# Second graph convolution of a four-layer GNN kernel: one fp32 product over the neighbours becomes three products of split operands, with new turns for the late stages

**Profile.** How to read it: one execution, slowest core, us unless ns; L and a number is a source line. 1 busy time by engine, 2 the same in 40 slices (tenths; PEclk the granted TensorE clock), 3 DMA queues, 4 the chain that set the end, 5 groups by cost and what they waited for, 6 DMA issues and landing times.

```text
span 570.5 us, 9638 instructions
## 1 busy us (share of the span) xinstructions
PE 549.5 (96%) x2927; PEld 432.0 (76%) x2927; DVE 462.0 (81%) x1322; ACT 442.6 (78%) x918; POOL 162.2 (28%) x268
## 2 busy tenths in 40 slices
PE   5998999999999999999999999999989999999995
PEld 4654344888886788888888888887667878787884
DVE  6998687899768999898888777896577878778785
ACT  4998895999878878788768656576669787888883
POOL 3442403233730000000000002042456565664530
PEclk9999999999999999999999999999999999999996
DMA  7400000120000000000000000000000000000101
GB/s 239 141 2 1 1 1 1 30 120 2 2 1 0 1 1 2 0 1 1 2 0 1 1 1 2 0 1 1 1 0 21 20 28 30 18 20 20 57 26 68
DMA packets 5666, 12.30 MB, mean 22 GB/s; under 512 B 752, under 2 KB 1392, under 8 KB 5488
## 3 DMA queue, kind: packets, MB, share of 16 engines
q1 hardware_dynamic: 4896, 10.49, 5.2%
q10 hardware_dynamic: 720, 1.20, 0.6%
HBM read 7.49 MB, written 4.19 MB: 20 GB/s over the span
## 4 chain that ended last, share of the span: by engine, by line
PE 51%; DVE 8%; ACT 3%; issue 2%; POOL 1%; DVEq 0%; ACTq 0%; POOLq 0%
PE PS L1248 18%; PE PS L1257 12%; PE PS L1014 6%; PE PS L1021 4%; PE PS L1213 3%; PE PS L1189 2%; PE PS L1172 2%; PE PS L1157 2%; PE PS L1155 2%; DVE gates L992 1%; DVE ig L974 1%; DVE tstats L459 1%; PE PS L1199 1%; DVE cell L976 1%; POOL norm L485 1%
## 5 line engine op out<-in xcount | busy, mean ns | idle before, releaser
L727 ACT ACTIVATE gates<-PS,gate_bias 128x512 f32<-128x512 f32 (+1 forms) x230 | 145.6, 673 | 31.8 <-PE PS L1257 24.0
L1248 PE MATMUL PS<-h_hi,w 128*128 128x512 f32 (+1 forms) x460 | 145.4, 385 | 0.5 <-ACT gates L727 0.4
L1248 PEld LDWEIGHTS PS<-h_hi,w 128*128 128x128 f32 x460 | 86.4, 188 | 17.7 <-issue 1.2
L1248 PE MATMUL PS<-h_lo,w 128*128 128x512 f32 (+1 forms) x230 | 88.1, 383 | 0.0
L1257 PE MATMUL PS<-s_hi,w 128*128 128x512 f32 (+1 forms) x256 | 82.4, 383 | 1.0 <-DVE s_lo L996 0.8
L568 POOL TENSOR_TENSOR early<-h_hi,h_lo 128x512 f32<-128x512 f32 (+1 forms) x17 | 21.4, 1266 | 198.9 <-DVE h_lo L996 195.4
L459 DVE BATCH_NORM_STATS2 tstats<-X 128x6 f32<-128x128 f32 x256 | 55.8, 280 | 5.7 <-DMA X<-in_x 4.8
L992 DVE TENSOR_TENSOR gates<-gates 128x512 f32<-128x512 f32 (+1 forms) x66 | 44.2, 669 | 14.2 <-ACT gates L742 13.7
L1257 PEld LDWEIGHTS PS<-s_hi,w 128*128 128x128 f32 x256 | 48.1, 188 | 9.9 <-DVE s_lo L996 2.4
L441 ACT ACTIVATE st<-X,norm 128x128 f32<-128x128 f32 x114 | 48.1, 507 | 6.7 <-POOL norm L505 6.6
L742 ACT ACTIVATE gates<-cell 128x512 f32<-128x512 f32 (+1 forms) x50 | 30.6, 611 | 27.9 <-DVE cell L979 27.9
(11 more groups left out here) (134 smaller groups left out, 1148.6 us busy)
## 6 DMA issues: line engine op xcount, KB each, us to landing
X<-in_x SPq DMA_DIRECT2D x16, 256.0 KB, 4.0
out<-X SPq DMA_DIRECT2D x15, 256.0 KB, 2.0
raw_w<-in_lstm SPq DMA_DIRECT2D x1, 2048.0 KB, 7.6
mats<-in_mats ACTq DMA_DIRECT2D x1, 640.0 KB, 9.2
out<-X SPq DMA_DIRECT2D x2, 128.0 KB, 1.7
graph<-in_graph ACTq DMA_DIRECT2D x1, 192.0 KB, 4.2
rows<-in_rows ACTq DMA_DIRECT2D x1, 192.0 KB, 8.2
mats<-in_mats ACTq DMA_DIRECT2D x1, 128.0 KB, 4.7
```

Of the source, the lines that this page charges most:

```text
L727: nc.scalar.activation(gates[:, n % 2, gate, 0:width(p)], bank(gate, n, p), func, bias=gate_bias[:, col:col + 1]).then_inc(s(name + "_done ...
L1248: last = mm(bank(gate, n, p), wt[:, p - 1, gate, :], windows((h_hi, h_lo)[part], p, j, half, u), start=k == 0, stop=k == 2 and j == 0)
```

**Timings so far.**

| what | value |
|---|---|
| time, median of 3 runs | 570.25 us (570.02 to 571.42) |
| the profiled execution: its time, its span | 572.29 us, 570.5 us |
| mean granted TensorE clock | 0.991 |
| PE busy | 549.5 us, 96% |
| PEld busy | 432.0 us, 76% |
| DVE busy | 462.0 us, 81% |
| ACT busy | 442.6 us, 78% |
| POOL busy | 162.2 us, 28% |

**Reference program.**

```python
h = jnp.maximum(_layernorm(x, axis=-1), 0.0)
x = x + _L0_gnn_ref(...)      # aggregate, two dense layers with batch norm
h = jnp.maximum(_layernorm(x, axis=-1), 0.0)
x = x + _L1_gnn_ref(...)      # two graph convolutions, then LSTMs over windows of 1 to 4 nodes
h = jnp.maximum(_layernorm(x, axis=-1), 0.0)
x = x + _L2_gnn_ref(h, adj, ...)
h = jnp.maximum(_layernorm(x, axis=-1), 0.0)
x = x + _L3_gnn_ref(h, adj, ...)   # masked attention of one head

def _L2_gnn_ref(x, adj, w1_loop, w1_neigh, b1, w2_loop, w2_neigh, b2):
    def _graph_conv(x, adj, w_loop, w_neigh, b):
        loop = jnp.einsum('bnd,dh->bnh', x, w_loop)
        neigh = jnp.einsum('nm,bmh->bnh', adj, jnp.einsum('bnd,dh->bnh', x, w_neigh))
        return loop + neigh + b
    h = jax.nn.relu(_graph_conv(x, adj, w1_loop, w1_neigh, b1))
    h = jax.nn.relu(_graph_conv(h, adj, w2_loop, w2_neigh, b2))
    return (x + h) * 0.5
```

**Modification.** The adjacency is split once by GpSimd into `at_hi` and `at_lo` (float32r). ScalarE's copy of `neigh2` is now written as float32r (`n2_hi`), and a new VectorE stage `low2` subtracts it from the PSUM bank into `n2_lo`. In `conv2` the fp32 product gives way to three: high by high, low by high, and, behind a wait for the lower part, high by low. The bank of `neigh2` is free only when `low2` has read it. The lags and the order of the stages in a turn change on all four engines, and so do the closing lists, which now begin earlier (on TensorE at `neigh1.10`).

```diff
--- before.py
+++ after.py
...
-LATE_PE = ((0, "back"), (1, "l2_turn"), (2, "neigh2"), (4, "scores"), (1, "neigh1"), (5, "turn_probs"),
-           (2, "conv2"), (5, "attend"), (3, "l3_turn"), (1, "conv1"), (3, "values"))
-LATE_ACT = ((1, "neigh1"), (0, "l2_norm"), (3, "l3_ht"), (1, "conv1"), (4, "exponent"), (0, "l2_ht"),
-            (1, "neigh2"), (4, "probs_t"), (2, "l3_norm"))
-LATE_DVE = ((4, "values"), (0, "back"), (0, "stats_in"), (4, "scores"), (5, "inverse_sum"), (4, "row_max"),
-            (2, "conv2"), (2, "stats"), (5, "result"))
-LATE_POOL = ((3, "add_half"), (0, "gather"), (4, "l3_params"), (1, "l2_params"))
+LATE_PE = ((2, "neigh1"), (6, "turn_probs"), (3, "conv2"), (4, "l3_turn"), (2, "conv1"), (4, "values"), (0,
+            "back"), (6, "attend"), (1, "l2_turn"), (2, "neigh2"), (4, "scores"))
+LATE_ACT = ((3, "l3_ht"), (0, "l2_norm"), (1, "conv1"), (4, "exponent"), (0, "l2_ht"), (1, "neigh2"), (2,
+            "l3_norm"), (4, "probs_t"), (0, "neigh1"))
+LATE_DVE = ((4, "conv2"), (4, "stats"), (5, "values"), (7, "inverse_sum"), (1, "back"), (7, "result"), (1,
+            "stats_in"), (5, "scores"), (3, "low2"), (5, "row_max"))
+LATE_POOL = ((7, "add_half"), (4, "gather"), (6, "l2_params"), (8, "l3_params"))
...
 CLOSING_PE = pieces_of("""
-l2_turn.11 back.12 scores.8 neigh2.10 turn_probs.7 neigh1.11 back.13 conv2.10 l3_turn.9 conv1.11 values.9
-back.14 attend.7 l2_turn.12 neigh2.11 l3_turn.10 scores.9 neigh1.12 turn_probs.8 conv1.12 values.10 conv2.11
-l2_turn.13 scores.10 back.15 neigh2.12 neigh1.13 conv1.13 conv2.12 turn_probs.9 neigh2.13 l3_turn.11 attend.8
-l2_turn.14 values.11 conv2.13 scores.11 l3_turn.12 neigh1.14 turn_probs.10 conv1.14 attend.9 l2_turn.15
-back.16 values.12 attend.10 turn_probs.11 neigh2.14 scores.12 l3_turn.13 neigh1.15 conv2.14 values.13 conv1.15
-l2_turn.16 scores.13 neigh1.16 neigh2.15 conv1.16 conv2.15 attend.11 neigh2.16 l3_turn.14 turn_probs.12
-conv2.16 values.14 attend.12 l3_turn.15 scores.14 turn_probs.13 values.15 attend.13 l3_turn.16 scores.15
-values.16 turn_probs.14 scores.16 attend.14 turn_probs.15 attend.15 turn_probs.16 attend.16
+neigh1.10 turn_probs.6 conv2.9 l3_turn.8 conv1.10 values.8 back.12 attend.6 l2_turn.11 neigh2.10 scores.8
+neigh1.11 turn_probs.7 conv2.10 l3_turn.9 conv1.11 values.9 back.13 attend.7 l2_turn.12 neigh2.11 scores.9
+neigh1.12 turn_probs.8 conv2.11 l3_turn.10 conv1.12 values.10 back.14 attend.8 l2_turn.13 neigh2.12 scores.10
+neigh1.13 turn_probs.9 conv2.12 l3_turn.11 conv1.13 values.11 back.15 attend.9 l2_turn.14 neigh2.13 scores.11
+neigh1.14 turn_probs.10 conv2.13 l3_turn.12 conv1.14 values.12 back.16 attend.10 l2_turn.15 neigh2.14
+scores.12 neigh1.15 turn_probs.11 conv2.14 l3_turn.13 conv1.15 values.13 attend.11 l2_turn.16 neigh2.15
+scores.13 neigh1.16 turn_probs.12 conv2.15 l3_turn.14 conv1.16 values.14 attend.12 neigh2.16 scores.14
+turn_probs.13 conv2.16 l3_turn.15 values.15 attend.13 scores.15 turn_probs.14 l3_turn.16 values.16 attend.14
+scores.16 turn_probs.15 attend.15 turn_probs.16 attend.16
 """)
...
+        at_hi = sb("at_hi", [P, P], F32R)
+        at_lo = sb("at_lo", [P, P], F32R)
...
-            early = sb("early", [P, 6, 2, GC], scope=zone)
+            early = sb("early", [P, 5, 2, GC], scope=zone)
+            n2_hi = sb("n2_hi", [P, 2, GC], F32R, scope=zone)
+            n2_lo = sb("n2_lo", [P, 2, GC], F32R, scope=zone)
...
+            nc.gpsimd.tensor_copy(at_hi[:], AT).then_inc(s("at_split"), 1)
+            pool.wait_ge(s("at_split"), 1)
+            nc.gpsimd.tensor_tensor(at_lo[:], AT, at_hi[:].bitcast(F32), ALU.subtract)
...
-                "neigh2": copied("neigh2", early[:, L2_N2], "l2_n2", "l2_c2", "l2_n2e"),
+                "neigh2": copied("neigh2", n2_hi, "l2_n2", "l2_c2", "l2_n2e"),
...
+            def low2(g, par):
+
+                dve.wait_ge(s("l2_n2e"), g + 1)
+                past(dve, s("l2_c2"), g - 1)
+                nc.vector.tensor_tensor(n2_lo[:, par, 0:width_of(g)], PS[:, BANK["neigh2"], 0:width_of(g)],
+                                        n2_hi[:, par, 0:width_of(g)].bitcast(F32), ALU.subtract).then_inc(s("l2_n2l"), 1)
...
             def l2_n2(g, par):
                 pe.wait_ge(s("l2_r"), g + 1)
-                past(pe, s("l2_n2e"), g)
+                past(pe, s("l2_n2l"), g)
                 past(pe, s("l3_we"), taken("neigh2", "values", g))
                 per_token_tile(BANK["neigh2"], early[:, L2_R, par, 0:width_of(g)], mats[:, M_N2, :]).then_inc(s("l2_n2"), 1)
 
             def l2_c2(g, par):
                 pe.wait_ge(s("l2_n2e"), g + 1)
                 past(pe, s("l2_x"), g)
+                sums = PS[:, BANK["conv2"], 0:width_of(g)]
                 per_token_tile(BANK["conv2"], early[:, L2_R, par, 0:width_of(g)], mats[:, M_L2, :])
-                mm(tiles(PS[:, BANK["conv2"], 0:width_of(g)]), ones_bf[:], repeated(c2_rows[:], LATE_TILES[g]), start=False, stop=False,
-                   skip_group_check=True)
-                mm(PS[:, BANK["conv2"], 0:width_of(g)], AT, early[:, L2_N2, par, 0:width_of(g)], start=False, stop=True,
-                   skip_group_check=True).then_inc(s("l2_c2"), 1)
+                mm(tiles(sums), ones_bf[:], repeated(c2_rows[:], LATE_TILES[g]), start=False, stop=False, skip_group_check=True)
+                for at in (at_hi, at_lo):
+                    mm(sums, at[:], n2_hi[:, par, 0:width_of(g)], start=False, stop=False, skip_group_check=True)
+                pe.wait_ge(s("l2_n2l"), g + 1)
+                mm(sums, at_hi[:], n2_lo[:, par, 0:width_of(g)], start=False, stop=True, skip_group_check=True).then_inc(s("l2_c2"), 1)
...
-                past(pe, s("l2_n2e"), taken("values", "neigh2", g))
+                past(pe, s("l2_n2l"), taken("values", "neigh2", g))
...
```

More of the change, by code:

```diff
@@ L185 @@
+turn_probs.13 conv2.16 l3_turn.15 values.15 attend.13 scores.15 turn_probs.14 l3_turn.16 values.16 attend.14
+scores.16 turn_probs.15 attend.15 turn_probs.16 attend.16
 """)
 CLOSING_ACT = pieces_of("""
-exponent.8 neigh1.11 l3_ht.9 l2_norm.12 conv1.11 l3_norm.10 l2_ht.12 l3_ht.10 neigh1.12 neigh2.11 probs_t.8
-l2_norm.13 conv1.12 l2_norm.14 l2_ht.13 exponent.9 neigh1.13 neigh2.12 conv1.13 l3_norm.11 probs_t.9 l3_ht.11
-neigh2.13 l3_norm.12 l2_ht.14 exponent.10 neigh1.14 l2_norm.15 l3_ht.12 probs_t.10 conv1.14 exponent.11
@@ L190 @@
-l2_ht.15 l3_norm.13 probs_t.11 neigh2.14 neigh1.15 l2_norm.16 l3_ht.13 exponent.12 conv1.15 l2_ht.16 neigh1.16
-neigh2.15 conv1.16 l3_norm.14 neigh2.16 l3_ht.14 probs_t.12 l3_norm.15 exponent.13 l3_ht.15 probs_t.13
-l3_norm.16 l3_ht.16 exponent.14 exponent.15 probs_t.14 probs_t.15 exponent.16 probs_t.16
+l3_ht.9 l2_norm.12 conv1.11 exponent.8 l2_ht.12 neigh2.11 l3_norm.10 probs_t.8 neigh1.12 l3_ht.10 l2_norm.13
+conv1.12 exponent.9 l2_ht.13 neigh2.12 l3_norm.11 probs_t.9 neigh1.13 l3_ht.11 l2_norm.14 conv1.13 exponent.10
@@ L193 @@
+l2_ht.14 neigh2.13 l3_norm.12 probs_t.10 neigh1.14 l3_ht.12 l2_norm.15 conv1.14 exponent.11 l2_ht.15 neigh2.14
+l3_norm.13 probs_t.11 neigh1.15 l3_ht.13 l2_norm.16 conv1.15 exponent.12 l2_ht.16 neigh2.15 l3_norm.14
+probs_t.12 neigh1.16 l3_ht.14 conv1.16 exponent.13 neigh2.16 l3_norm.15 probs_t.13 l3_ht.15 exponent.14
+l3_norm.16 probs_t.14 l3_ht.16 exponent.15 probs_t.15 exponent.16 probs_t.16
 """)
 CLOSING_DVE = pieces_of("""
-values.8 back.12 inverse_sum.7 scores.8 row_max.8 back.13 stats_in.12 conv2.10 stats.10 values.9 back.14
@@ L196 @@
[L196 to L200, removed]
@@ L201 @@
-row_max.15 inverse_sum.14 result.13 scores.16 inverse_sum.15 row_max.16 result.14 inverse_sum.16 result.15
-result.16
+conv2.8 stats.8 values.7 inverse_sum.5 back.11 result.5 stats_in.11 scores.7 low2.9 row_max.7 conv2.9 stats.9
+values.8 inverse_sum.6 back.12 result.6 stats_in.12 scores.8 low2.10 row_max.8 conv2.10 stats.10 values.9
+inverse_sum.7 back.13 result.7 stats_in.13 scores.9 low2.11 row_max.9 conv2.11 stats.11 values.10
+inverse_sum.8 back.14 result.8 stats_in.14 scores.10 low2.12 row_max.10 conv2.12 stats.12 values.11
@@ new lines @@
+inverse_sum.9 back.15 result.9 stats_in.15 scores.11 low2.13 row_max.11 conv2.13 stats.13 values.12
+inverse_sum.10 back.16 result.10 stats_in.16 scores.12 low2.14 row_max.12 conv2.14 stats.14 values.13
+inverse_sum.11 result.11 scores.13 low2.15 row_max.13 conv2.15 stats.15 values.14 inverse_sum.12 result.12
+scores.14 low2.16 row_max.14 conv2.16 stats.16 values.15 inverse_sum.13 result.13 scores.15 row_max.15
+values.16 inverse_sum.14 result.14 scores.16 row_max.16 inverse_sum.15 result.15 inverse_sum.16 result.16
@@ L203 @@
 """)
 CLOSING_POOL = pieces_of("""
[L205 to L208, removed]
+add_half.5 gather.8 l2_params.6 l3_params.4 add_half.6 gather.9 l2_params.7 l3_params.5 add_half.7 gather.10
+l2_params.8 l3_params.6 add_half.8 gather.11 l2_params.9 l3_params.7 add_half.9 gather.12 l2_params.10
@@ L209 @@
+l3_params.8 add_half.10 gather.13 l2_params.11 l3_params.9 add_half.11 gather.14 l2_params.12 l3_params.10
```

(6 more changed lines are left out.)

**Forecast.** The prediction took TensorE to bound the late part, at 9.69 us a group. From 570.25 us it took 3.4 for cheaper products and 2.6 for the bank's wait, added 1.5 given back: about 565.8 us, range 561.5 to 571.0.

**After the run.** About level: a run takes 0.47% less time than it did.

| | before | after |
|---|---|---|
| median | 571.65 us (20 runs) | 568.55 us (20 runs) |
| lowest to highest | 570.02 to 572.36 | 567.12 to 570.45 |
| ratio of after to before | | 0.9953, 95% interval 0.9944 to 0.9963 |
| span of the profiled execution | 570.5 us | 566.9 us |

The change is 0.47% faster, 2.7 us by the ratio. The kernel before had a median of 570.25 us in the three runs that the forecast started from, of 571.65 us in these twenty, and of 570.29 and 570.17 us in 23 and 17 later ones. Its profiled execution took 572.29 us and is one of its longest (lowest to highest of all: 569.72 to 572.36), that of the changed kernel took 568.73 us, close to its median.

The account below looks back on a forecast made before the run.

Parts of the forecast that it names:

- TensorE sets the pace there: Late part, 480 to 500 us: TensorE busy 19.98 of 20 us, one group of four tiles every 9.69 us.
- Three products (of operands split into a high and a low part, type float32r) save 0.21 us a group: Product over the neighbours: 0.86 us becomes 0.65, over 15 full groups and two halves, 3.4 us in all.
- The wait of 0.24 us on the PSUM bank that the values and the second neighbours' product share goes: Second neighbours' product, 1.13 us instead of 0.89 in the chain: the new turns remove this about 11 times, 2.6 us.
- What the ends give back: Longer way through the turns, and a drain with TensorE idle already and VectorE full: 1 to 2 us lost.
- VectorE's lower part is hidden: Per group: about 0.70 us more makes VectorE 8.5 us, below TensorE's 9.5, hidden if its turn comes early enough.
- The way in which I feared the kernel to end slower: VectorE delivers late, each group waits 0.4 us or more, the drain loses 3 us: about 573 us; slower 0.14.

**Why the forecast had the direction and the parts, but not their size.**

The forecast was 4.45 us off the time before: 3.4 us for cheaper products, 2.6 us for a wait on a PSUM bank that the new order removes, and 1.5 us given back at the end. Measured were 2.7 us. The time of 568.55 us lies in the forecast range of 561.5 to 571.0. The mechanism was right in the main, and two terms of the sum were too large: the bank's wait was worth 1.7 us and not 2.6, because it was counted in groups that do not have it, and the products were worth 1.9 to 2.4 us and not 3.4. Against that 0.9 us were given back and not 1.5. With the lower figure for the products that makes 1.9 + 1.7 - 0.9 = 2.7 us.

**Main cause of the outcome.** The late part is bound by TensorE, and the new order with the new product brings its period in the regular turns from 9.68 to 9.28 us a group: 0.24 us by taking out the wait on the bank, 0.16 to 0.17 us by the products. Neither part does it alone. The new order with the old fp32 product was 0.8 us faster than the kernel before (ratio 0.9986). The new product in the old order was 2.7 us slower (ratio 1.0047); with VectorE's piece for the lower part left out of that kernel, so that its result is not complete, it was 0.9 us faster than the kernel before (0.9984) and took 9.65 us a group. Order and product together are 2.7 us faster (0.9953). The products pay in full only where the new order gives ScalarE's and VectorE's pieces slack.

**TensorE sets the pace there: right.** It is busy 20.00 of 20 us after the change too, and the chain of waits in the middle has only its matmuls.

**Three products (of operands split into a high and a low part, type float32r) save 0.21 us a group: too much, it was 0.17.** This is one step that failed. I took 0.217 us for one product from a stretch of the LSTM where part of the matmuls have 448 columns instead of 512. In the second convolution, at 512 columns, they took 0.23 us each, 0.69 us for three. From the bias rows' product to the end of the sum it was 1.08 us before (412.37 to 413.45) and 0.91 after (412.59 to 413.50). 15 times 0.17 is 2.5 us. The two groups of half width, which the forecast took as half a saving each, gained nothing: they took 0.55 us before (547.97 to 548.52), and 0.61 and 1.06 us after (543.35 to 543.96, 549.15 to 550.21). The products themselves are cheaper there too, 0.47 us where the third had no wait for VectorE's lower part, which shows in the changed kernel with that part left out (542.90 to 543.37); in the changed kernel it came late for both. Between the two kernels that differ only in the product (new order with old and with new product) the traces give 2.4 us from the first group's sum to the last attend, and the ratios 1.9 us, with intervals that leave about 0.8 us either way. The Trainium skill's page "FP8 and Floating Point Precision", in its TensorE Precision Notes, says that true fp32 takes four passes through the array; the trace agrees roughly, with 0.86 us for the fp32 product beside 0.23 us for one float32r product of the same width, 3.7 times as much.

**The wait of 0.24 us on the PSUM bank that the values and the second neighbours' product share goes: right in size, wrong in number.** This is the other step that failed. With the order alone the period fell from 9.68 to 9.44 us, exactly by it. But I counted it eleven times. The chain of the kernel before shows the 1.13 us only eight times, all before 491 us, in the regular turns; the closing list behind them did not have that wait, and one of the eight is still there in the changed kernel. Seven times 0.24 is 1.7 us, and 1.70 us is what the order alone saved up to group 9. With only the scores put ahead of the second neighbours' product in the kernel before, half of the wait moved to the scores, which read the same copy of the values (0.57 us instead of 0.44), the period was 9.57 us and the kernel 0.9 us faster (0.9985).

**What the ends give back: 1 to 2 us forecast, about 0.9 measured, and one cause was missing.** The order alone had gained 1.70 us up to group 9 and 0.8 us in all, so 0.9 us went behind it. The forecast gave a longer way through the turns and a drain, the stretch behind the last group's sum, in which TensorE is idle already. The traces show such a drain: the new list moves about 2.7 us of TensorE work out of it, but from the last group's sum to the last attend it is only 0.7 us shorter at full clock, 12.82 us in the changed kernel with idle matmuls put into its waits against 13.50 us with the old closing lists. What the forecast left out is the clock. In the drain TensorE waits for short chains through the other engines. In the changed kernel it was busy 3.67 of the 6.00 us before 556 us, and then its granted clock fell to 0.5, which is 1.2 GHz. With idle matmuls put into the waits the clock stayed at 1.00 and the kernel took 566.65 us, about 1.1 us less. The Trainium skill's page "TensorE: Matmul & The Clock Gate", in "Part 1: The HAM clock gate", says that the clock has two levels and that activity sets which one; the filled drain agrees, with 1.00 in place of 0.57 from 556 to 560 us. The kernel before pays this only at times. Its profiled execution did (its last attends ran at 0.50), but 29 of 40 recorded executions had a mean clock of 0.997 or 0.998, and none of the 20 of the changed kernel had more than 0.996, nor any of the 12 with the new order and the old product. So the new order brings a part of this loss with it.

**VectorE's lower part is hidden: right for the full groups of the new order, and not for the old one.** VectorE rose from 16.08 to 17.75 of 20 us, and with its piece left out the changed kernel took 568.06 us with the same 9.28 us a group, a ratio of 0.9949 beside 0.9953, inside each other's intervals. In the two half groups it was late, by 0.14 us in the first and 0.59 us in the second, and of this only the first shows in the stretches (0.16 us). In the old closing lists the same piece made 3.45 us (60.60 against 57.15 us from group 9 to 16, with equal work for TensorE), with one wait of TensorE on it of 1.47 us. The way in which I feared the kernel to end slower, with VectorE late for every group, is so in part: in the old order VectorE's piece costs time in the closing lists, but in the regular turns the 9.65 us a group stayed when it was left out, and the wait there is for ScalarE's copy. The new order averts both.

**What stays open.** The executions of the kernel before spread over 2.6 us, those of the changed kernel over 3.3 us. Part of that goes with the granted clock (means of 0.995 and 0.996 in the changed kernel's runs of 567.1 to 567.9 us, 0.992 to 0.994 in those of 568.5 to 570.5), but in the kernel before there were also runs 1.3 us apart at the same mean of 0.998, and what sets those was not looked into. Nor is it shown why the clock of the kernel before falls in some executions and not in others; the full clock in its last attends is read from kernels with the same closing lists, as its own profile is of an execution with the fall. How much the old order with the new product would lose with a better place for the lower part was not tried either.

**What to carry to other kernels.**

- When an engine that sets the pace gets cheaper work, look at what stands just behind it in the same turn: a copy by another engine that ends 0.1 us before it is needed turns the saving into a wait. Here 0.17 us of saving became 0.03 in the old turns, and all of it came through once the order let that copy end 0.5 us before the first weight load that needs it.
- Count a wait only where the trace shows it. A stall that recurs in regular turns need not recur in the closing list behind them (7 times here, not 11), and what the turns gain can be given back in part behind them (0.9 of 1.7 us here).
- Before comparing one stretch of two kernels, see that it holds the same pieces and had the same granted clock. Here four pieces had moved across the mark, and the clock alone made 1.5 us in the last stretch of kernels with the same closing lists.
- Take the price of an instruction from rows of its own width, and look at small last groups by themselves: the products were cheaper there too, but the operand they need came late.

**What the runs showed of the hardware.**

- A float32r product of 128x512 follows the next one after 0.23 us, an fp32 product of the same shape after 0.86 us. From the start of the bias rows' product to the end of the sum that is 0.91 us with the three float32r products and 1.08 with the fp32 one. At 256 columns it is 0.47 us (where the third product did not wait) and 0.55 us.
- In the drain of the changed kernel TensorE was 7.21 of 10 us busy from 550 to 560 us and its granted clock was 0.50 from 557 to 559 us: eight matmuls of attend took 1.72 us where they take 0.89 at full clock. All 20 executions had a mean clock of 0.992 to 0.996. Ten idle fp32 products of 256 columns, put into the waits, kept the clock at 1.00 and made the kernel 1.1 us faster, although they are more work.
